# Projection units ahead of the scores in the even slots of attention, on one NeuronCore

## The chip, the cores and the metric

The kernel runs on one core of one Trainium2 chip. The metric is the device time of one execution in microseconds (us). TensorE does the matmuls, VectorE, ScalarE and GpSimd the elementwise work, and SyncE issues the DMAs. Each engine runs its own list of instructions in order; they meet at semaphores.

## The reference, cut to what matters

A gated cross attention and a gated feed-forward layer with quantised weights, for 8 sequences of 100 tokens and a width of 1024:

```python
x = x + tanh(g_xattn) * attn(layernorm(x), ctx, Wq, Wkv_expand, Wout)   # 16 heads of 64, causal
x = x + tanh(g_ffn) * ffn(layernorm(x), w1, w2)                         # 1024 -> 4096 -> 1024

# attn: q = xn @ Wq.T;  k, v = split(ctx @ Wkv_expand.T)
#       softmax(where(causal, q k^T / 8, min)) v @ Wout.T
# ffn:  weights are rounded to -1, 0, 1 times mean(|w|), activations to 8 bits per token, gelu between
```

Only the first 100 rows of the context are read, since the mask is causal.

## The kernel before, in words

Attention is cut into 8 column blocks c of 128 (two heads each) and two halves of four sequences. Its softmax groups are numbered 0 to 31: group g is one head of one block and one half. The program walks through **slots** s, one group each; all four engines have a loop over s, and what they do in a slot is written out by hand.

TensorE, in an even slot s: `scores(s // 2)` (L1228) computes the scores of groups s and s + 1, in two PSUM banks, as two mask matmuls (L1237) and eight small ones (L1243). It waits for the exponentials of groups s - 2 and s - 1, which read the same banks. Then come the slot's **projection units** (`project`, L1194), each into one of three banks in turn: K or V of a block and half (L1210, L1216), Q (L1186, three float16 products per chunk; Q is spread over three slots by `part_of_q`), and M, a product of `ones` with a diagonal that VectorE built of a weight's largest values (L1206), by which every partition gets them. A unit waits until the unit three before it has been read. Then `turn_p` (L1253) transposes the probabilities of group s - 2, and in even slots `weigh_v` (L1266) multiplies them with V.

VectorE, per slot: the reciprocal of the sums of group s - 1 (L963), the minimum over the scores of group s (`least`, L970), clips of rounded weight tiles with even numbers (L901), in odd slots the low half of an attention block (L955), copies of V (L895), `scale` of a weight job (peak from M at L808, powers and factors L812 to L828), `largest` of the next job (L800, and the diagonal L801), `split_lo` (L833), and sums of magnitudes of odd tiles (L907). Weight jobs are the blocks of Wq (2 to 7) and Wout (8 to 15).

ScalarE, per slot: four exponentials (L663), sign steps of odd tiles (L619), copies of K (L612) and Q (L614), the copy of the transposed P (L678), in even slots the attention block (L684), `split_hi` (L603), and sums of magnitudes of even tiles (`abs_tile`, L631). Its copy of K has to be there before the first products of Q in the same slot.

Weight tiles of 512 KB come through four stage buffers (`load_tile`, L427), the magnitudes of w1 in slots 0 to 12, five tiles in two slots: three in an even one, two in an odd one. SyncE loads tile n + 4 once tile n is measured. From slot 15 on the w1 tiles come again, GpSimd rounds them (L517) and VectorE (even) or ScalarE (odd) finish them one slot later.

```python
for s in range(NGROUP + 3):            # TensorE
    if s < NGROUP and s % 2 == 0:
        scores(s // 2)
    for unit in slot_units.get(s, []):
        project(*unit, part_of_q.get((s, unit), range(KC)))
```

Of the kernel before, what the change touches and what calls it, by code (L numbers as in the profile page):

```python
# [35 lines left out]
KC = H // P  # L36
# [12 lines left out]
NTILE = FC  # L49
# [15 lines left out]
def flamingo_layer(nc, x_tok, x_t, ctx_t, wq, wkv, wv, wout, w1, w2, g_attn, g_ffn, out_t):  # L65
    with ExitStack() as ctx:
# [161 lines left out]
        COPIED = {u: sum(reader[v[1]] is reader[u[1]] for v in unit_order[:n + 1]) for n, u in enumerate(unit_order)}  # L228
        HEAD_START = {29: 0, 30: 1, 31: 2}

        def unit_copied(e, unit):
# [47 lines left out]
        def tiles_rounded(s):  # L279

            return [n // (2 * NTILE) * NTILE + n % NTILE for n in tiles_of.get(s, []) if n // NTILE % 2]
# [288 lines left out]
        def _(act):  # L570
# [82 lines left out]
            act.wait_ge(g_in, 32)  # L653
            nc.scalar.activation(gt[:], gates[:], ACT.Tanh).then_inc(gate_done, 1)
            for s in range(NGROUP + 3):
                if s < NGROUP:
                    act.wait_ge(min_done, s + 1)
                    if s >= NSM:
                        act.wait_ge(p_turned, s - NSM + 1)
                    if s >= 2:  # L660
                        act.wait_ge(rcp_done, s - 1)
                    for b in range(HB):
                        last = nc.scalar.activation(sm[:, s % NSM, b, :], bank[3 + s % 2][0:S, b * S:(b + 1) * S],  # L663
                                                    ACT.Exp, bias=least[:, s % 2, b:b + 1], scale=-1.0,
                                                    accum_out=ssum[:, s % 2, b:b + 1])
                    last.then_inc(exp_done, 1)
                for t in tiles_rounded(s - 1):
                    if not by_dve(t):
                        sign_tile(t)
                for unit in slot_units.get(s, []):  # L670
                    if unit[1] in "KQ":
                        copy_unit(*unit)
                if 2 <= s < NGROUP + 2:
                    g = s - 2
# [11 lines left out]
                if s - 2 in job_slot:  # L686
                    split_hi(job_slot[s - 2])
                for n in tiles_of.get(s, []):
                    if n // NTILE % 2 == 0 and not abs_by_dve(n // (2 * NTILE) * NTILE + n % NTILE):
                        abs_tile(n)  # L690

# [87 lines left out]
        def _(dve):  # L779
# [185 lines left out]

            for s in range(NGROUP):
                if s:
                    invert_sums(s - 1)
                dve.wait_ge(scores_done, s + 1)
                nc.vector.tensor_reduce(least[:, s % 2, :],  # L970
                                        bank[3 + s % 2][0:S, 0:HALF].rearrange("p (b k) -> p b k", b=HB),
                                        AX.X, ALU.min).then_inc(min_done, 1)
                for t in tiles_rounded(s - 1):
                    if by_dve(t):
                        clip_tile(t)
                if s >= 5 and s % 2 == 1:
                    attn_low((s - 5) // 2)
# [13 lines left out]
                if s - 3 in job_slot:  # L991
                    split_lo(job_slot[s - 3])
                for n in tiles_of.get(s, []):
                    if n // NTILE % 2 == 0 and abs_by_dve(n // (2 * NTILE) * NTILE + n % NTILE):
                        sum_tile(n)
                if s == MEAN_SLOT - 1:
# [168 lines left out]
        def _(pe):  # L1165
# [235 lines left out]
            project(0, "Q", 1)  # L1401
            for s in range(NGROUP + 3):
                if s < NGROUP and s % 2 == 0:
                    scores(s // 2)
                for unit in slot_units.get(s, []):
                    project(*unit, part_of_q.get((s, unit), range(KC)))
# [80 lines left out]
```

## Time and profile before

| | us |
|---|---|
| median of 3 runs (lowest, highest) | 490.61 (489.98, 492.72) |
| the profiled execution | 490.17 |
| its span | 488.4 |
| busy: TensorE, VectorE, ScalarE, GpSimd | 432.9, 289.2, 261.7, 156.0 |

Busy time is summed over the whole span; it doesn't tell which engine another one waits for. Attention's slots 2 to 31 lie between 59 and 236 us, output projection and feed-forward layer behind them.

### The profile page before, as it was taken

The numbers are of one execution on the slowest core, as the hardware profiler recorded it, in microseconds if no ns is written. First come the engines' busy times: TensorE is split into PE (matmuls) and PEld (weight loads), VectorE is DVE, ScalarE is ACT, GpSimd is POOL, SyncE is SP. The second block draws the span as 40 slices with busy tenths as digits, with TensorE's granted clock in tenths as the row PEclk, the third lists the DMA queues.
The fourth block names the chain that finished last, engine by engine and source line by source line (L and its number), as shares of the span: only waits on it lengthen the run. The fifth ranks groups of instructions, "written<-read, shape, count | busy, mean of one in ns | idle before, by whom it ended". The sixth has DMA issues, their size and how long they took to land.

```text
span 488.4 us, 8053 instructions
## 1 busy us (share of the span) xinstructions
PE 432.9 (89%) x2950; PEld 266.9 (55%) x2950; DVE 289.2 (59%) x600; ACT 261.7 (54%) x584; POOL 156.0 (32%) x144
## 2 busy tenths in 40 slices
PE   0676999997988889879899999999998789999996
PEld 0355575665665657646556665455443356565553
DVE  2587784867879898862222843879787564112211
ACT  3464767767666767865367883677666450000000
POOL 1202021111257777851000002478659650000000
PEclk9998999999999999999999999999999999999999
DMA  7960486887239868679459633549997962200010
GB/s 224 290 252 3 150 284 236 313 280 292 85 132 327 296 210 289 218 238 372 176 172 343 231 117 130 160 148 255 214 206 232 230 126 49 81 34 34 36 53 36
DMA packets 51752, 92.19 MB, mean 189 GB/s; under 512 B 29664, under 2 KB 31712, under 8 KB 51584
## 3 DMA queue, kind: packets, MB, share of 16 engines
q1 hardware_dynamic: 51712, 91.67, 58.8%
q8 instruction: 24, 0.39, 0.3%
q14 instruction: 16, 0.13, 0.1%
HBM read 81.82 MB, written 3.28 MB: 174 GB/s over the span
## 4 chain that ended last, share of the span: by engine, by line
PE 54%; DVE 21%; DMA 7%; ACT 6%; issue 5%; POOL 4%; SPq 2%; ACTq 0%; POOLq 0%; DVEq 0%
PE pair L1186 21%; PE pair L1388 17%; PE pair L1216 4%; PE pair L1351 3%; DMA region_c<-ctx_t 3%; DVE region_w L901 2%; POOL region_i L517 2%; DVE wm L800 2%; PE bank L1266 2%; DVE region_w L833 2%; PE pair L1210 2%; DVE h_part L1066 2%; ACT region_aw L732 2%; POOL region_i L537 2%; DMA stage<-w 2%
## 5 line engine op out<-in xcount | busy, mean ns | idle before, releaser
L1351 PE MATMUL pair<-region_w,region_q 128*128 128x512 fp8e4 (+1 forms) x448 | 88.3, 379 | 1.2 <-ACT region_aw L732 1.1
L517 POOL TENSOR_SCALAR region_i<-stage,wtot 128x1024 int16<-128x1024 f32 x64 | 74.7, 1178 | 46.0 <-DVE region_w L901 26.2
L1186 PE MATMUL pair<-region_x,region_w 128*128 128x400 f16 x384 | 69.0, 333 | 7.2 <-ACT region_h L612 4.8
L553 POOL TENSOR_TENSOR region_q<-region_q,srcp 100x400 f32<-100x400 f32 x32 | 38.1, 1189 | 114.7 <-DVE srcp L963 114.7
L1186 PE MATMUL pair<-region_aw 128*128 128x400 f16 x384 | 66.8, 333 | 3.2 <-DVE region_aw L955 3.2
L1351 PEld LDWEIGHTS pair<-region_w,region_q 128*128 128x128 bf16 (+1 forms) x448 | 38.9, 98 | 46.2 <-ACT region_aw L732 1.8
L1186 PEld LDWEIGHTS pair<-region_x,region_w 128*128 128x128 f16 x384 | 36.6, 98 | 36.4 <-ACT region_h L612 8.4
L1186 PEld LDWEIGHTS pair<-region_aw 128*128 128x128 f16 x384 | 37.1, 98 | 29.8 <-issue 2.1
L631 ACT ACTIVATE region_i<-stage 128x1024 bf16<-128x1024 f32 x45 | 47.7, 1060 | 4.8 <-DMA stage<-w 3.3
L1153 DVE TENSOR_TENSOR region_q<-pair,region_q 128x384 f32<-128x384 f32 (+1 forms) x16 | 9.2, 575 | 62.5 <-PE pair L1388 61.1
L1388 PE MATMUL pair<-region_aw,region_w 128*128 128x416 bf16 x256 | 45.2, 339 | 0.0
L1388 PE MATMUL pair<-region_h,region_w 128*128 128x384 bf16 x256 | 42.3, 326 | 0.0
L1066 DVE TENSOR_REDUCE h_part<-region_aw 128x1 f32<-128x1024 f32 x25 | 30.3, 1214 | 18.3 <-ACT region_aw L732 18.3
L1210 PE MATMUL pair<-region_c,region_w 128*128 128x400 f32 x64 | 25.9, 553 | 17.0 <-DMA region_c<-ctx_t 17.0
L537 POOL TENSOR_SCALAR region_i<-region_aw,row 128x1024 int16<-128x1024 f32 x25 | 31.1, 1257 | 17.2 <-DVE row L1075 9.7
L1388 PEld LDWEIGHTS pair<-region_aw,region_w 128*128 128x128 fp8e4 x256 | 25.0, 98 | 19.9
L732 ACT ACTIVATE region_aw<-pair,row 128x1024 f32<-128x1024 f32 x25 | 27.8, 1112 | 15.0 <-PE pair L1351 15.0
L619 ACT ACTIVATE region_w<-region_i 128x1024 fp8e4<-128x1024 int16 x32 | 33.6, 1061 | 1.6 <-POOL region_i L517 1.6
L1388 PEld LDWEIGHTS pair<-region_h,region_w 128*128 128x128 fp8e4 x256 | 24.8, 98 | 16.1
L663 ACT ACTIVATE region_q<-pair,least 100x100 f32<-100x100 f32 x64 | 21.2, 345 | 16.9 <-DVE least L970 16.9
L1216 PE MATMUL pair<-region_w,region_c 128*100 128x128 f32 x256 | 29.7, 274 | 0.0
L1216 PEld LDWEIGHTS pair<-region_w,region_c 128*100 128x100 f32 x256 | 28.2, 167 | 0.7
(153 smaller groups left out, 657.4 us busy)
## 6 DMA issues: line engine op xcount, KB each, us to landing
stage<-w SPq DMA_DIRECT2D x120, 512.0 KB, 4.5
region_w<-wq SPq DMA_DIRECT2D x8, 512.0 KB, 4.7
region_w<-wout SPq DMA_DIRECT2D x8, 512.0 KB, 5.5
region_w<-x_tok SPq DMA_DIRECT2D x8, 400.0 KB
region_x<-x_t SPq DMA_DIRECT2D x4, 800.0 KB, 6.4
region_w<-wkv SPq DMA_DIRECT2D x8, 256.0 KB, 4.4
out_t<-region_q SPq DMA_DIRECT2D x8, 208.0 KB, 1.9
out_t<-region_q SPq DMA_DIRECT2D x8, 192.0 KB, 1.9
```

Of the source, the lines that this page charges most:

```text
L517: nc.gpsimd.tensor_scalar(wint[:, int_slot(t), :], stage_tile(n), wtot[:, p // 2, 2:3], 0.0, ALU.mult, ALU.add).then_inc(w_int, 1)
L537: nc.gpsimd.tensor_scalar(hint[:, c % 2], h_rows[:, t % 2, c, :], row[:, 8, t:t + 1], 0.0, ALU.mult, ALU.add).then_inc(h_int, 1)
L553: nc.gpsimd.tensor_tensor(sm[:, g % NSM], sm[:, g % NSM], srcp[:, g % 2, :].to_broadcast([S, HB, S]), ALU.mult).then_inc(normed, 1)
L619: nc.scalar.activation(quantised_tile(t), wint[:, int_slot(t), :].rearrange("p (k m) -> p k m", k=KC), ACT.Sign, saturate=False).then_inc( ...
L631: nc.scalar.activation(wint[:, 0, :].bitcast(BF16), stage_tile(n), ACT.Abs, accum_out=wsum[:, p // 2, i:i + 1]).then_inc(abs_done, 1)
L732: nc.scalar.activation(h_rows[:, t % 2, c, :], pair[i % 2][:, :], ACT.Gelu, scale=row[:, 6, t:t + 1])\
L1066: last = nc.vector.tensor_reduce(h_part[:, t % 2, c:c + 1], h_rows[:, t % 2, c, :], AX.X, ALU.max, apply_absolute_value=True)
L1186: last = nc.tensor.matmul(out, wk[a], xk[b], start=(k == first and n == 0), stop=(k == final and n == 2))
L1210: last = nc.tensor.matmul(bank[u % 3][:, 0:HALF], w[:, k, :], ctx_sb[:, k, t], start=(k == 0), stop=(k == LC - 1))
L1216: last = nc.tensor.matmul(bank[u % 3][0:S, b * P:(b + 1) * P], ctx_sb[:, k, n * S:(n + 1) * S], w[:, LC + k, :], start=(k == 0), stop=(k = ...
L1351: last = nc.tensor.matmul(out[g * REST:g * REST + w, :], x, w1_q[:, j:j + 4, kk, :], start=(kk == 0), stop=(kk == KC - 1))
L1388: last = nc.tensor.matmul(bank[(2 + u) % 4][:, 0:(CUT, WIDE)[half]], w2_q[:, o, kk, :], hq[half][:, kk, :], start=(kk == 0), stop=(kk == F ...
```

## The change

`lead(s)` names the first units of an even slot from 2 to 30, up to and with the first of kind K, Q or V (slots without one have no lead). They are M and half a Q in slots 2, 10, 14, 18 and 22, Q alone in 6, 26 and 28, K of the first half in 4 and 8, and M with that K in 12, 16, 20 and 24. In these slots TensorE runs the lead ahead of the scores; ScalarE takes the copy of a leading K, the sign steps and the absolute tiles ahead of the exponentials; VectorE takes clips and tile sums ahead of the minimum. In all slots ScalarE copies K and Q ahead of the sign steps that are left.

```diff
+        def lead(s):
+            units = slot_units.get(s, [])
+            first = [n for n, u in enumerate(units) if u[1] in "KQV"][:1] if 2 <= s < NGROUP and s % 2 == 0 else []
+            return units[:first[0] + 1] if first else []
...
# ScalarE
             for s in range(NGROUP + 3):
+                for unit in lead(s):
+                    if unit[1] == "K":
+                        copy_unit(*unit)
+                if lead(s):
+                    take_tiles(s)
                 if s < NGROUP:
                     act.wait_ge(min_done, s + 1)
...
-                for t in tiles_rounded(s - 1):
-                    if not by_dve(t):
-                        sign_tile(t)
                 for unit in slot_units.get(s, []):
-                    if unit[1] in "KQ":
+                    if unit[1] == "Q" or unit[1] == "K" and unit not in lead(s):
                         copy_unit(*unit)
+                if not lead(s):
+                    for t in tiles_rounded(s - 1):
+                        if not by_dve(t):
+                            sign_tile(t)
...
# VectorE
                 if s:
                     invert_sums(s - 1)
-                dve.wait_ge(scores_done, s + 1)
...
+                if not lead(s):
+                    take_minima(s)
                 for t in tiles_rounded(s - 1):
                     if by_dve(t):
                         clip_tile(t)
+                if lead(s):
+                    sum_tiles(s)
+                    take_minima(s)
...
# TensorE
             for s in range(NGROUP + 3):
+                for unit in lead(s):
+                    project(*unit, part_of_q.get((s, unit), range(KC)))
                 if s < NGROUP and s % 2 == 0:
                     scores(s // 2)
-                for unit in slot_units.get(s, []):
+                for unit in slot_units.get(s, [])[len(lead(s)):]:
                     project(*unit, part_of_q.get((s, unit), range(KC)))
```

TensorE, the head of slot 20 or 24. Before, the last of the scores, then M, four K matmuls (both halves) and the first of Q:

```order
L1243 MATMUL bank<-region_h 100x100
L1206 MATMUL pair<-region_d,ones 128x128
L1210 MATMUL pair<-region_c,region_w 128x400 x4
L1186 MATMUL pair<-region_x,region_w 128x400 x6
L1253 MATMUL bank<-ident,region_q 100x100 x4
```

Now, from the transpose that ends the slot before:

```order
L1286 MATMUL bank<-ident,region_q 100x100 x4
L1239 MATMUL pair<-region_d,ones 128x128
L1243 MATMUL pair<-region_c,region_w 128x400 x2
L1270 MATMUL pair<-region_m,ident_b 100x400
L1270 MATMUL bank<-region_m,ident_b 100x400
```

M and half of K stand ahead of the mask matmuls with which the scores begin.

VectorE, slot 16, from `split_lo` of slot 15 on. Before:

```order
L833 SCALAR_TENSOR_TENSOR region_w<-region_w,ws 128x1024
L963 RECIPROCAL srcp<-ssum 100x4
L970 TENSOR_REDUCE least<-pair 100x4
L901 TENSOR_SCALAR region_w<-region_i 128x1024 x2
L808 TENSOR_REDUCE wg<-pair 128x1
```

Now:

```order
L854 SCALAR_TENSOR_TENSOR region_w<-region_w,ws 128x1024
L984 RECIPROCAL srcp<-ssum 100x4
L922 TENSOR_SCALAR region_w<-region_i 128x1024 x2
L990 TENSOR_REDUCE least<-pair 100x4
L829 TENSOR_REDUCE wg<-pair 128x1
```

The two clips stand ahead of the minimum; the peak of M's product (L829) stays behind it.

ScalarE, from the exponentials of slot 3 to those of slot 4. Before:

```order
L663 ACTIVATE region_q,ssum<-bank,least 100x100 x4
L678 COPY region_q<-bank 100x400
L631 ACTIVATE region_i,wsum<-stage 128x1024
L663 ACTIVATE region_q,ssum<-pair,least 100x100 x4
L612 COPY region_h<-pair 128x400 x2
```

Now:

```order
L682 ACTIVATE region_q,ssum<-bank,least 100x100 x4
L698 COPY region_q<-bank 100x400
L637 ACTIVATE region_i,wsum<-stage 128x1024
L618 COPY region_h<-pair 128x400
L637 ACTIVATE region_i,wsum<-stage 128x1024 x2
L682 ACTIVATE region_q,ssum<-pair,least 100x100 x4
```

Three absolute tiles with one K copy between them stand ahead of the exponentials of slot 4, where there was one tile.

## Rows read from the trace of the kernel before

**Rows 1.** Windows, columns as named in its second line.
```profile
core 0: us, PE busy (x) PEld busy (x) DVE busy (x) ACT busy (x) POOL busy (x), PEclk, DMA share, GB/s
140.00:190.00 50.00, 43.09 (x362) 30.47 (x360) 44.87 (x93) 35.91 (x101) 38.95 (x30) 1.00 0.80 281
236.00:488.00 252.00, 241.30 (x1427) 132.64 (x1427) 122.35 (x252) 107.97 (x138) 71.52 (x64) 1.00 0.51 144
```

**Rows 2.** TensorE's waits, 60 to 260 us: total, times, longest.
```profile
PE pair L1237 <- ACT region_q L663: 6.0, 7, 1.7
PE pair L1206 <- DVE region_d L801: 5.5, 8, 0.8
PE pair L1186 <- ACT region_h L612: 4.8, 5, 1.5
```

**Rows 3.** Timeline of TensorE, slots 18 to 22: start, duration, operation, [idle before].
```profile
155.24 0.46 PE L1206 MATMUL pair<-region_d,ones 128*128 128x128 f32 x2 [0.85 <-DVE region_d L801]
155.54 3.72 PE L1186 MATMUL pair<-region_x,region_w 128*128 128x400 f16 x21
...
166.43 0.46 PE L1206 MATMUL pair<-region_d,ones 128*128 128x128 f32 x2 [0.76 <-DVE region_d L801]
166.72 2.85 PE L1210 MATMUL pair<-region_c,region_w 128*128 128x400 f32 x8
...
180.22 0.46 PE L1206 MATMUL pair<-region_d,ones 128*128 128x128 f32 x2 [0.85 <-DVE region_d L801]
```

**Rows 4.** Timeline of VectorE, slots 17 to 20.
```profile
153.74 1.35 DVE L801 TENSOR_SCALAR region_d<-ident,wm 128x128 f32<-128x128 f32 x1
...
155.56 0.68 DVE L901 TENSOR_SCALAR region_w<-region_i 128x1024 fp8e4<-128x1024 int16 x1
...
161.56 0.63 DVE L955 SCALAR_TENSOR_TENSOR region_aw<-bank,ws,region_aw 128x400 f16<-128x400 f32 x1 [0.72 <-ACT region_aw L684]
162.39 0.69 DVE L895 COPY region_h<-pair 100x512 f32<-100x512 f32 x1 [0.20 <-PE pair L1216]
164.14 0.69 DVE L895 COPY region_h<-pair 100x512 f32<-100x512 f32 x1 [1.05 <-PE pair L1216]
...
167.48 0.54 DVE L970 TENSOR_REDUCE least<-pair 100x4 f32<-100x400 f32 x1
...
170.28 1.85 DVE L827 TENSOR_TENSOR wi<-wi,gt 128x1 f32<-128x1 f32 x1
```

**Rows 5.** Timeline of TensorE, slots 26 to 29.
```profile
200.51 0.34 PE L1237 MATMUL pair<-region_m,ident_b 100*100 100x400 bf16 x1 [1.71 <-ACT region_q L663]
...
210.18 0.34 PE L1237 MATMUL pair<-region_m,ident_b 100*100 100x400 bf16 x1 [1.45 <-ACT region_q L663]
...
218.83 1.34 PE L1186 MATMUL pair<-region_aw 128*128 128x400 f16 x7 [1.90 <-DVE region_aw L955]
```

**Rows 6.** Timeline of VectorE, slot 26.
```profile
201.94 0.57 DVE L970 TENSOR_REDUCE least<-pair 100x4 f32<-100x400 f32 x1 [1.36 <-PE bank L1243]
```

**Rows 7.** Timeline of TensorE: scores of slot 8, transpose in slot 10, M of slot 16.
```profile
92.70 0.34 PE L1237 MATMUL pair<-region_m,ident_b 100*100 100x400 bf16 x1 [0.60 <-ACT region_q L663]
...
109.63 0.51 PE L1253 MATMUL bank<-ident,region_q 100*100 100x100 f32 x4
...
141.45 0.46 PE L1206 MATMUL pair<-region_d,ones 128*128 128x128 f32 x2 [0.76 <-DVE region_d L801]
```

**Rows 8.** Timeline of VectorE, slot 2: behind the sum of tile 3, and tile 7.
```profile
62.02 0.17 DVE L963 RECIPROCAL srcp<-ssum 100x4 f32<-100x4 f32 x1
...
65.86 1.22 DVE L907 TENSOR_REDUCE wsum<-stage 128x1 f32<-128x1024 f32 x1 [0.74 <-DMA stage<-w]
```

**Rows 9.** The chain that ended last, slot 10: start, duration, what.
```profile
105.00 7.51 DMA stage<-w
```

**Rows 10.** Timeline of VectorE, slot 14.
```profile
131.81 0.16 DVE L827 TENSOR_TENSOR wi<-wi,gt 128x1 f32<-128x1 f32 x1
```

**Rows 11.** TensorE before attention: its timeline, then a window with its columns as in rows 1.
```profile
39.67 1.32 PE L1176 MATMUL bank<-ident,region_w 100*128 100x100 f32 x8 [2.52 <-POOL region_w L544]
...
41.00:43.00 2.00, 2.00 (x14) 2.00 (x14) 1.73 (x4) 1.48 (x3) 0.00 (x0) 0.50 0.00 0
```

More of the change, by code:

```diff
@@ L654, in _, with take_tiles @@
             nc.scalar.activation(gt[:], gates[:], ACT.Tanh).then_inc(gate_done, 1)
-            for s in range(NGROUP + 3):
+            def take_tiles(s):
+                for t in tiles_rounded(s - 1):
+                    if not by_dve(t):
+                        sign_tile(t)
+                for n in tiles_of.get(s, []):
+                    if n // NTILE % 2 == 0 and not abs_by_dve(n // (2 * NTILE) * NTILE + n % NTILE):
+                        abs_tile(n)
+            for s in range(NGROUP + 3):
+                for unit in lead(s):
[3 more added lines that the diff above has]
+                    take_tiles(s)
                 if s < NGROUP:
@@ L666, in _ @@
                     last.then_inc(exp_done, 1)
-                for t in tiles_rounded(s - 1):
-                    if not by_dve(t):
-                        sign_tile(t)
                 for unit in slot_units.get(s, []):
-                    if unit[1] in "KQ":
+                    if unit[1] == "Q" or unit[1] == "K" and unit not in lead(s):
                         copy_unit(*unit)
+                if not lead(s):
+                    for t in tiles_rounded(s - 1):
+                        if not by_dve(t):
+                            sign_tile(t)
                 if 2 <= s < NGROUP + 2:
@@ L687, in _ @@
                     split_hi(job_slot[s - 2])
-                for n in tiles_of.get(s, []):
-                    if n // NTILE % 2 == 0 and not abs_by_dve(n // (2 * NTILE) * NTILE + n % NTILE):
-                        abs_tile(n)
+                if not lead(s):
+                    for n in tiles_of.get(s, []):
+                        if n // NTILE % 2 == 0 and not abs_by_dve(n // (2 * NTILE) * NTILE + n % NTILE):
+                            abs_tile(n)
             def centre(n):
@@ L963, in invert_sums, with take_minima @@
                 nc.vector.reciprocal(srcp[:, g % 2, :], ssum[:, g % 2, :]).then_inc(rcp_done, 1)
-            for s in range(NGROUP):
-                if s:
-                    invert_sums(s - 1)
+            def take_minima(s):
                 dve.wait_ge(scores_done, s + 1)
@@ L972, in _, with sum_tiles @@
                                         AX.X, ALU.min).then_inc(min_done, 1)
+            def sum_tiles(s):
+                for n in tiles_of.get(s, []):
+                    if n // NTILE % 2 == 0 and abs_by_dve(n // (2 * NTILE) * NTILE + n % NTILE):
+                        sum_tile(n)
+            for s in range(NGROUP):
+                if s:
+                    invert_sums(s - 1)
+                if not lead(s):
+                    take_minima(s)
                 for t in tiles_rounded(s - 1):
@@ L992, in _ @@
                     split_lo(job_slot[s - 3])
-                for n in tiles_of.get(s, []):
-                    if n // NTILE % 2 == 0 and abs_by_dve(n // (2 * NTILE) * NTILE + n % NTILE):
-                        sum_tile(n)
+                if not lead(s):
+                    sum_tiles(s)
                 if s == MEAN_SLOT - 1:
```

## The prediction

> **What bounds the kernel now.** I read busy time by stage first. TensorE is the busiest engine from the end of attention on, 241.30 of 252 us, but from 140 to 190 us VectorE is busy 44.87 of 50 us and TensorE 43.09 [rows 1]. Then the waits of TensorE between 60 and 260 us: 6.0 us ahead of scores for exponentials, 4.8 us ahead of the first Q products for a copy of K, 5.5 us ahead of the small product M for VectorE's diagonal (L801) [rows 2]. The first two are those that a unit ahead of the scores can cover. The timeline of slots 18 to 22 shows how the third arises: M of slot 18 starts at 155.24, 0.15 us after L801's end (153.74 + 1.35 [rows 4]), with the scores of that slot already run ahead of it; the next such M are at 166.43 and 180.22 [rows 3]. On VectorE the same stretch is nearly gapless [rows 4]: copy of V, largest (L800, L801), split, minimum, two clips, peak and scales. So in slots 16 to 24 the pace is a loop through VectorE and TensorE of 180.22 - 155.24 = 24.98 us per four slots, with 0.72 + 0.20 + 1.05 = 1.97 us of idle VectorE in it [rows 4]; 23.0 us are work.
>
> **The cost, part by part.** No arithmetic is added or removed. Units, tiles, copies and minima change places; no DMA is moved on SyncE, but what SyncE waits for comes at other times.
>
> *Slots 16 to 24.* Before, scores and minimum of an even slot needed nothing of that slot; VectorE took the minimum at once, then had the peak from M ready. Now the scores stand behind M and a unit, and M stands behind VectorE's largest of the slot before. VectorE, when it has delivered the diagonal, can only clip until the scores are there. Slot 18, on VectorE from the start of M: M 0.30, the 21 products 3.72, scores until the minimum can start 1.43 (201.94 - 200.51) [rows 3, 5, 6]: the minimum starts 5.4 us after M, where it started before M. Then minimum 0.46 and what VectorE has up to the copy of V's second half: 164.14 - 155.56 = 8.58, less 1.97 idle, less the clip of 0.60 that now lies in the wait, 6.0. Sum 11.9 from M to that copy, against 8.90 before [rows 3, 4]: **+3.0**. TensorE alone would be at that copy in 0.15 + 8.90 + 1.4 = 10.4 (its old way, with the scores put in), so VectorE ends last. Slot 20: M 0.29, half of K's 2.85, scores 1.43: the minimum starts 3.15 after M, before it was 167.48 - 166.43 = 1.05; two clips of 1.20 move into that wait: **+0.9**. The K copy ahead of exponentials takes away the wait for K [rows 2], but VectorE still ends last, so it buys nothing here. Per loop +3.9; two loops, M of slot 16 (141.45 [rows 7]) to M of slot 24: **+7.8 us**.
>
> *Slots 2 to 16.* In slot 2, M waits for VectorE in both orders; before, scores filled that wait, now they come after the unit: +1.4, the time of scores. That is given back by slot 6, where the first waits for exponentials and a K copy [rows 2] are covered. But weight tiles now meet four buffers in a burst: two at the end of an odd slot, three at the head of the next, so the last of three lands in the buffer that the first of the odd slot has just freed. The nearest row: a sum ended at 62.02, SyncE loaded its buffer again, the next sum in it began at 65.86: 3.85 us [rows 8]; the longest piece of this kind on the chain is 7.51 us from 105.00 [rows 9], with other loads ahead of it. I take 3.85, since in the new order those others are landed. In slot 6 the second sum then starts near 88.05 and the minimum follows at 89.2; exponentials 1.3, Q, P and attention copies 1.35, split 1.05, exponentials 1.3 put the scores of slot 8 at 94.9, where they ran at 92.70 [rows 7] with the K unit (1.4) still to do: +0.8. In slot 8 ScalarE's second absolute tile ends near 101.5, its exponentials at 102.8, the attention copy at 104.15, so VectorE finds the peak of weight job 4 only near 105.2: Q's first product in slot 9 waits for it 1.8 us, M of slot 10 another 1.4 us, and that unit with its scores ends near 112.7 against 109.63 [rows 7]: +3.1. Slots 12 to 15 have M waits of 0.5 to 2 us where scores used to stand, and lose the K wait: M of slot 16 comes at 144.25 against 141.45: **+2.8 us** for this part, with all four loads at 3.85. Bounds: without any such wait I get -1.0 in place of +2.8; at 7.5 each, 4 x 3.7 = 15 more.
>
> *Slots 24 to 31.* Scores of slots 26 and 28 waited 1.71 and 1.45 us for exponentials [rows 5]. The unit put ahead covers both: -0.7 (the chain from M of slot 24 reaches the scores at its start + 10.0, against + 9.1 before, but Q's 1.65 us are then done) and -1.35. Late next: the wait of 1.90 at 218.83 for the low half of attention [rows 5]; now exponentials of slot 28 stand on ScalarE just ahead of the P and attention copies, so it grows by 1.35. After slot 31 nothing changes, and TensorE is busy 241.30 of 252 us [rows 1]: a shift there goes through to the end.
>
> Sum: 2.8 + 7.8 - 0.7 - 1.35 + 1.35 = **+9.9 us**. The profiled execution took 490.17 us, so 500.1; it lies 0.44 under the median of the runs. I say 500. About 0.5% is what a measurement of this kernel can tell from no change.
>
> One size in this rests on how VectorE and GpSimd meet: L827 took 1.85 us at 170.28 and L801 1.35 at 153.74 [rows 4], where L827 took 0.16 before GpSimd began to round [rows 10]; by the same measure L801 has 1.1 too much, and with two smaller cases such excess is some 3.8 us per loop. I keep it as it is. If the new order took all of it out, two loops would be 7.6 us shorter; if it doubled, as much longer.
>
> **The rivals.**
> *Faster: TensorE sets the pace.* If VectorE had slack, so that M never waited and no tile was late, the waits for exponentials and for K would go, 6.0 + 4.8 = 10.8 us: 479. It decides from the point where VectorE's work per loop, 24.98 - 1.97 = 23.0, plus its new idle time (4.8 in slot 18, 0.8 in slot 20) stays under TensorE's, the same 24.98 less waits of some 3 us: VectorE would need 6 to 7 us less work in the loop [rows 4]. For it: from slot 4 to 8 VectorE is not full. 0.08.
> *Loads do not bite.* SyncE's queue frees earlier, since tiles are measured earlier. The first part is then -1.0, the time 496. 0.15.
> *Loads are late.* At 7.5 us in two to four places: 508 to 515. 0.1.
> *The clock falls in the new waits.* TensorE would wait 1.4 to 3.5 us ahead of M in slots 10 to 24. In this trace, a wait of 2.52 us ended at 39.67, and the granted clock was 0.50 from 41 to 43 us [rows 11], the lower of the two levels (1.2 of 2.4 GHz). Against it: after waits up to 1.90 in attention [rows 5] the clock stayed at 1.00, as from 140 to 190 us [rows 1]. Two to three us at half clock lose 1.0 to 1.5 us, in up to eight slots: 508 to 512. 0.12. The Trainium skill, TensorE: Matmul & The Clock Gate (HAM oscillation — how this bites in real kernels), holds that idle gaps between bursts of matmuls bring the array back to half rate each time anew. That speaks against this change; by it the time would be that of this rival, by the waits in attention so far it would be 500.
> *No visible change.* Loads do not bite and the excess of VectorE goes: 9.9 - 3.8 - 7.6 = -1.5, 489. 0.05.
> My forecast keeps 0.5.
>
> **Numbers.** Predicted 500 us. From 492, which takes in 496 and half of the excess gone, to 512, which takes in the clock and two late loads. Faster by over 0.5%: 0.08; within 0.5%: 0.07, from the last rival and the edge of the second; slower: 0.85.
>
> **What would show it.** In the profile of the changed kernel: TensorE's wait for exponentials ahead of scores near 0 and for the K copy near 0; its wait ahead of M for VectorE's diagonal from 5.5 up to 15 us or more; VectorE's wait for scores ahead of minima (little before) some 5 us in slots 18 and 22; the M of slots 16, 20 and 24 28.8 us apart; a wait for a stage load ahead of the last sum of slots 6 and 10. Wrong: if loops stay at 25 us the VectorE argument falls; if sums and absolute tiles never wait for a load, the second part does; if the granted clock shows 0.5 in attention, the clock rival holds.

## The result, and the profile after

The changed kernel takes 501.23 us, the median of 4 runs (498.83 to 504.12), beside 491.67 us for the kernel before (4 runs, 489.98 to 493.00): ratio 1.0199, 95% interval 1.0129 to 1.0269. It is slower, and whether by more or less than 2% the interval leaves open. Timed again on another occasion beside kernels of the experiments it was 501.28 against 491.90: 1.0212 (1.0160 to 1.0263). Medians here are of all executions; ratios leave out those over 1.5% above the fastest of the same kernel.

| profiled execution | before | after |
|---|---|---|
| its time | 490.17 | 502.36 |
| its span | 488.4 | 500.6 |
| mean granted clock of TensorE | 0.995 | 0.976 |
| busy: TensorE, VectorE | 432.9, 289.2 | 441.7, 289.9 |

The medians differ by 9.6 us, the two profiled executions by 12.2. Positions below are of the latter. Line numbers have moved: M is L1239 (was L1206), K L1243 (L1210), Q and output projection L1219 (L1186), the mask L1270 (L1237), scores L1276 (L1243), the largest L821 (L800), its diagonal L822 (L801), powers L848 (L827), minimum L990 (L970), clip L922 (L901), sum L928 (L907), exponentials L682 (L663), absolute tile L637 (L631).

TensorE's waits from 60 to 270 us, after the change:

```profile
PE pair L1239 <- DVE region_d L822: 15.9, 8, 3.2
PE pair L1219 <- DVE region_aw L976: 4.3, 2, 2.9
PE pair L1239 <- DVE region_d L864: 2.2, 1, 2.2
...
PE pair L1270 <- ACT region_q L682: 1.3, 1, 1.3
PE pair L1219 <- DVE wg L829: 0.5, 1, 0.5
```

Against [rows 2], the waits that the change went for are gone: 6.0 us for exponentials became 1.3, and 4.8 us for the copy of K has no line any more. The wait for VectorE's diagonal went from 5.5 to 15.9 us. On VectorE, in the same stretch:

```profile
DVE least L990 <- PE bank L1276: 21.6, 6, 5.8
...
DVE wsum L928 <- DMA stage<-w: 8.8, 6, 2.7
```

and the same two before:

```profile
DVE least L970 <- PE bank L1243: 8.7, 6, 3.6
...
DVE wsum L907 <- DMA stage<-w: 8.0, 5, 2.3
```

The minimum now waits 21.6 us for scores instead of 8.7. The sums wait for loads about as long as before, but some of them now stand ahead of a minimum. ScalarE's absolute tiles wait longer for loads, first after, then before:

```profile
ACT region_i L637 <- DMA stage<-w: 13.3, 9, 4.0
```
```profile
ACT region_i L631 <- DMA stage<-w: 3.3, 6, 1.3
```

The two engines wait for each other in turn: TensorE with M for VectorE's largest, then VectorE with the minimum for the scores behind M and its unit. TensorE's timeline at M of slots 12, 16, 18, 20, 22 and 24, with what follows M of slot 20:

```profile
121.42 0.46 PE L1239 MATMUL pair<-region_d,ones 128*128 128x128 f32 x2 [3.18 <-DVE region_d L822]
...
146.45 0.46 PE L1239 MATMUL pair<-region_d,ones 128*128 128x128 f32 x2 [2.77 <-DVE region_d L822]
...
160.31 0.46 PE L1239 MATMUL pair<-region_d,ones 128*128 128x128 f32 x2 [1.00 <-DVE region_d L822]
...
173.99 0.46 PE L1239 MATMUL pair<-region_d,ones 128*128 128x128 f32 x2 [3.12 <-DVE region_d L822]
174.29 2.53 PE L1243 MATMUL pair<-region_c,region_w 128*128 128x400 f32 x4
176.61 0.54 PE L1270 MATMUL pair<-region_m,ident_b 100*100 100x400 bf16 x1
...
187.86 0.46 PE L1239 MATMUL pair<-region_d,ones 128*128 128x128 f32 x2 [1.00 <-DVE region_d L822]
...
201.54 0.46 PE L1239 MATMUL pair<-region_d,ones 128*128 128x128 f32 x2 [3.12 <-DVE region_d L822]
```

M of slot 16 comes 5.0 us later than in [rows 7] (146.45 against 141.45). From there to M of slot 24 it is 201.54 - 146.45 = 55.09 us, two loops of 27.55, where two of 24.98 were before: 5.1 more. Of a loop's 2.57, slots 18 to 20 take 2.49 (13.68 against 11.19 [rows 3]) and slots 20 to 22 take 0.08 (13.87 against 13.79). VectorE, at the heads of slots 18 and 20:

```profile
160.17 0.66 DVE L922 TENSOR_SCALAR region_w<-region_i 128x1024 fp8e4<-128x1024 int16 x1
165.58 0.57 DVE L990 TENSOR_REDUCE least<-pair 100x4 f32<-100x400 f32 x1 [4.74 <-PE bank L1276]
...
167.21 0.16 DVE L848 TENSOR_TENSOR wi<-wi,gt 128x1 f32<-128x1 f32 x1
...
170.23 1.28 DVE L916 COPY region_h<-pair 100x512 f32<-100x512 f32 x2
171.43 1.21 DVE L821 TENSOR_REDUCE wm<-region_w 128x1 f32<-128x1024 f32 x1
172.67 1.17 DVE L822 TENSOR_SCALAR region_d<-ident,wm 128x128 f32<-128x128 f32 x1
173.76 1.27 DVE L854 SCALAR_TENSOR_TENSOR region_w<-region_w,ws 128x1024 f16<-128x1024 f32 x1
174.96 0.17 DVE L984 RECIPROCAL srcp<-ssum 100x4 f32<-100x4 f32 x1
175.05 4.11 DVE L922 TENSOR_SCALAR region_w<-region_i 128x1024 fp8e4<-128x1024 int16 x2
179.07 0.55 DVE L990 TENSOR_REDUCE least<-pair 100x4 f32<-100x400 f32 x1
```

In slot 18 VectorE has one clip to do and then nothing for 4.74 us, in a stretch that had 1.97 us of idle time in four slots [rows 4]. In slot 20 nothing is idle, but the two clips in front of the minimum take 4.11 us. Before, they took 1.29:

```profile
167.94 1.29 DVE L901 TENSOR_SCALAR region_w<-region_i 128x1024 fp8e4<-128x1024 int16 x2
```

Behind M of slot 24 the last heads of attention:

```profile
213.28 0.33 PE L1270 MATMUL pair<-region_m,ident_b 100*100 100x400 bf16 x1
...
223.89 0.33 PE L1270 MATMUL pair<-region_m,ident_b 100*100 100x400 bf16 x1
...
229.51 5.24 PE L1219 MATMUL pair<-region_aw 128*128 128x400 f16 x21 [2.92 <-DVE region_aw L976]
...
241.10 3.73 PE L1219 MATMUL pair<-region_aw 128*128 128x400 f16 x21
```

Scores of slots 26 and 28 no longer wait (they did for 1.71 and 1.45 us [rows 5]). The first output projection starts 10.7 us later than in [rows 5], after a wait of 2.92 us instead of 1.90, and its 21 products take 5.24 us where 3.71 was their time before; from there to the end it stays 12.2 us later.

### The profile page after: what moved, and what is told of

Read it like the earlier page. It is cut to its first block, busy times and chain, and to the rows that moved or that the text cites. A ratio compares the mean times of both kernels' runs of the same rounds, so it can differ in the third digit from the quotient of the medians.

```text
span 500.6 us, 8053 instructions
## 1 busy us (share of the span) xinstructions
PE 441.7 (88%) x2950; PEld 270.4 (54%) x2950; DVE 289.9 (58%) x600; ACT 260.1 (52%) x584; POOL 151.4 (30%) x144
## 4 chain that ended last, share of the span: by engine, by line
PE 51%; DVE 24%; ACT 8%; DMA 6%; issue 5%; POOL 4%; SPq 1%; ACTq 0%; DVEq 0%; POOLq 0%
PE pair L1219 20%; PE pair L1421 16%; DVE region_w L922 3%; PE pair L1384 3%; DMA region_c<-ctx_t 3%; PE pair L1243 3%; PE pair L1249 3%; DVE wm L821 2%; DMA stage<-w 2%; DVE h_part L1099 2%; ACT region_q L682 2%; POOL region_i L543 2%; ACT region_aw L753 2%; PE pair L1276 2%; POOL region_i L523 2%
## 5 line engine op out<-in xcount | busy, mean ns | idle before, releaser
L1219 PE MATMUL pair<-region_x,region_w 128*128 128x400 f16 x384 | 72.4, 344 | 2.2 <-DVE region_x L908 1.7
L559 POOL TENSOR_TENSOR region_q<-region_q,srcp 100x400 f32<-100x400 f32 x32 | 33.3, 1042 | 134.7 <-DVE srcp L984 134.7
L1219 PE MATMUL pair<-region_aw 128*128 128x400 f16 x384 | 68.3, 338 | 4.3 <-DVE region_aw L976 4.3
L637 ACT ACTIVATE region_i<-stage 128x1024 bf16<-128x1024 f32 x45 | 48.0, 1067 | 17.8 <-DMA stage<-w 16.5
L1219 PEld LDWEIGHTS pair<-region_x,region_w 128*128 128x128 f16 x384 | 38.4, 101 | 32.0 <-issue 6.7
L1219 PEld LDWEIGHTS pair<-region_aw 128*128 128x128 f16 x384 | 37.5, 99 | 31.9 <-issue 4.8
L1186 DVE TENSOR_TENSOR region_q<-pair,region_q 128x384 f32<-128x384 f32 (+1 forms) x16 | 9.2, 575 | 62.5 <-PE pair L1421 61.1
L1243 PE MATMUL pair<-region_c,region_w 128*128 128x400 f32 x64 | 29.7, 600 | 17.0 <-DMA region_c<-ctx_t 17.0
L625 ACT ACTIVATE region_w<-region_i 128x1024 fp8e4<-128x1024 int16 x32 | 33.6, 1062 | 3.0 <-POOL region_i L523 3.0
L682 ACT ACTIVATE region_q<-pair,least 100x100 f32<-100x100 f32 x64 | 21.2, 345 | 25.4 <-DVE least L990 25.4
L922 DVE TENSOR_SCALAR region_w<-region_i 128x1024 fp8e4<-128x1024 int16 x32 | 32.7, 1030 | 2.1 <-POOL region_i L523 2.0
L1249 PE MATMUL pair<-region_w,region_c 128*100 128x128 f32 x256 | 31.4, 283 | 0.0
```

The source lines that it names most:

```text
L625: nc.scalar.activation(quantised_tile(t), wint[:, int_slot(t), :].rearrange("p (k m) -> p k m", k=KC), ACT.Sign, saturate=False).then_inc( ...
L637: nc.scalar.activation(wint[:, 0, :].bitcast(BF16), stage_tile(n), ACT.Abs, accum_out=wsum[:, p // 2, i:i + 1]).then_inc(abs_done, 1)
L922: nc.vector.tensor_scalar(quantised_tile(t), wint[:, int_slot(t), :].rearrange("p (k m) -> p k m", k=KC), 1.0, -1.0, ALU.min, ALU.max, sat ...
L1219: last = nc.tensor.matmul(out, wk[a], xk[b], start=(k == first and n == 0), stop=(k == final and n == 2))
L1243: last = nc.tensor.matmul(bank[u % 3][:, 0:HALF], w[:, k, :], ctx_sb[:, k, t], start=(k == 0), stop=(k == LC - 1))
L1249: last = nc.tensor.matmul(bank[u % 3][0:S, b * P:(b + 1) * P], ctx_sb[:, k, n * S:(n + 1) * S], w[:, LC + k, :], start=(k == 0), stop=(k = ...
```

## The experiments

For these, `lead(s)` was split in three: `pe_lead` for TensorE's order, `k_lead` for ScalarE's early K copy, `tiles_lead` for the clips, sums, sign steps and absolute tiles ahead. A diff shows what differs from the changed kernel; runs against "before" are of the same chip occasion.

**1. TensorE's lead alone** (K and Q copies early too, all tiles in their old place).

```diff
         def tiles_lead(s):
-            return lead(s)
+            return []
```

> The change without its move of weight tiles: TensorE runs the lead ahead of the scores, ScalarE copies a leading K ahead of the exponentials and K and Q ahead of sign steps, but clips, sums, sign steps and absolute tiles stand where they stood before the change. Theory (M behind VectorE is the main cost, late loads the second): the waits for stage loads ahead of exponentials and minima go, so M of slot 16 comes at 141 to 142 us, not 146.45; the loop of slots 16 to 24 stays at 27 to 29 us; the time is 496 to 498. Rival A (the tile moves carry the whole loss): 486 to 491, no loss left. Rival B (the tile moves cost nothing): 501 as the change.

Measured: 510.55 us against 489.75, ratio 1.0422 (1.0372 to 1.0473). The expectation fell, and so did both rivals. VectorE's wait for scores (60 to 270 us), then M of slot 20 on TensorE:

```profile
DVE least L1002 <- PE bank L1288: 55.6, 13, 6.1
```
```profile
177.68 0.46 PE L1251 MATMUL pair<-region_d,ones 128*128 128x128 f32 x2 [4.73 <-DVE region_d L834]
```

VectorE waits 55.6 us for scores instead of 21.6, because what could fill that time now stands behind the minimum; M waits 4.73 us instead of 3.12, and the M of slots 16, 20 and 24 are 29.9 and 30.0 us apart (147.80, 177.68, 207.68). So moving the tiles is what keeps the loss of the lead at 10 us. M of slot 16 was expected at 141 to 142 and came at 147.80, although the sums wait only 1.5 us for loads here: without late loads it is as late as in the change.

**2. Tiles alone** (TensorE's order and all copies of before).

```diff
         def pe_lead(s):
-            return lead(s)
+            return []
         def k_lead(s):
-            return lead(s)
+            return []
 # ScalarE: sign steps ahead of the copies of K and Q again
```

> The kernel before, with the tile moves of the change alone (clips and sums ahead of the minimum, sign steps and absolute tiles ahead of the exponentials in the slots that have a lead); TensorE's order and the K and Q copies are those of before. Theory: the bursts of five tiles over four buffers make exponentials of slots 4, 6, 8 and 10 late, and TensorE's waits ahead of scores grow by 1 to 3 us each: 494 to 498. In slots 16 to 24 little changes. Rival (loads are not late, only the order of units costs): 489 to 492.

Measured: 512.04 us, ratio 1.0439 (1.0378 to 1.0499); the size was missed by far. TensorE's wait for a K copy and a clip pair of VectorE:

```profile
PE pair L1231 <- ACT region_h L630: 15.5, 5, 4.4
```
```profile
178.54 4.11 DVE L934 TENSOR_SCALAR region_w<-region_i 128x1024 fp8e4<-128x1024 int16 x2
```

Clips ahead make the minimum late, the exponentials with it, and the copy of K stands behind them on ScalarE: TensorE waits 15.5 us for it, where it was 4.8 [rows 2]. That these waits are most of the cost was tested next.

**3. Tiles with the early copies** (as 2, but K and Q copied ahead of the sign steps, K of a lead ahead of the exponentials).

```diff
         def pe_lead(s):
-            return lead(s)
+            return []
```

> The tile moves of the change with all its copies (a leading K ahead of tiles and exponentials, K and Q ahead of sign steps), but TensorE in the order of before. Theory (the tile moves cost so much alone since the K copy stood behind the late exponentials, 15.5 us of TensorE's waits): that wait shrinks to under 4 us, and the time is 10 us or more under the tile moves alone: 494 to 501. Rival (the late minima and exponentials themselves cost it): 505 to 512.

Measured: 496.76 us against 489.93, ratio 1.0142 (1.0091 to 1.0193), 15 us under experiment 2. TensorE has no wait for a K copy any more, and this is left:

```profile
PE pair L1251 <- DVE region_d L834: 9.6, 6, 3.2
PE pair L1282 <- ACT region_q L694: 6.8, 4, 2.3
```

Its M of slots 16, 20 and 24 are 26.92 us apart (145.32, 172.24, 199.16): 1.9 us more per loop, without any unit ahead of scores. So tiles ahead of minima and exponentials, with the K copies that go with them, cost by themselves. In the change the loop is only 0.6 us longer than here (27.55).

**4. The early K and Q copies alone.**

```diff
         def pe_lead(s):
-            return lead(s)
+            return []
 # the same for k_lead and tiles_lead
```

> The kernel before, with the copies of K and Q ahead of the sign steps and nothing else of the change. Theory (VectorE sets the pace of slots 16 to 24, so the K copy is off the path there): the wait of TensorE for K (L1186 behind the copy, 4.8 us in five waits) shrinks by about 1 us in each of slots 16 and 20, but the time stays within 0.3% of the kernel before. Rival (the waits for K are on the path): 2 to 3 us faster.

Measured: 487.55 us (12 runs) against 489.75 (17), ratio 0.9970 (0.9944 to 0.9997): a small gain, at the edge of the 0.3% that was expected and within the 2 to 3 us of the rival. The wait for the K copy is 3.0 us instead of 4.8, and the M of slots 16, 20 and 24 are 24.12 and 24.09 us apart (139.48, 163.60, 187.69) instead of 24.98. So the K copy was on the path there, by about 0.9 us per loop.

**5. and 6. Filler products while M waits.** Unused products of `ones` with `ident` stand ahead of the wait of M in slots 2, 12, 16, 20 and 24, so that TensorE stays busy.

```diff
                 elif kind == "M":
+                    for _ in range({NJOB: 9, 9: 13, 11: 11, 13: 13, 15: 13}.get(c, 0)):
+                        nc.tensor.matmul(bank[u % 3][:, 2 * P:3 * P], ones[:], ident[:], start=True, stop=True)
                     pe.wait_ge(peaks_made
```

> The change, with 9 to 13 extra float32 products of two constants, 128 columns each, ahead of M in slots 2, 12, 16, 20 and 24, into a part of M's bank that nobody reads; they lie in the wait for VectorE's diagonal, so TensorE doesn't idle there. Theory (the clock falls after these waits, but VectorE mostly ends last there): the granted clock stays at 1.00 from 60 to 205 us, K and scores behind M take 1.5 and 1.1 us again; the time falls by only 1 to 3 us against the change (498 to 500), most of it from slot 2, where Q and scores follow M on the path. Rival A (the clock is the loss): 493 to 496. Rival B (the clock does not follow these waits): same clock and time as the change.

> The filled kernel once more, for a profile of it. Theory (the clock falls in the wait for M, but VectorE ends last there): granted clock 1.00 from 60 to 205 us; the half of K behind M takes 1.5 us, where the change took 2.3 to 2.8; the minima of slots 16, 20 and 24 start within 0.5 us of where they start in the change, counted from M; the time is within 2 us of the changed kernel. Rival (the clock is a large part of the loss): 4 us or more under the changed kernel.

Measured: 502.01 us, ratio 1.0252 (1.0210 to 1.0295); the second time 501.34 us, 1.0217 (1.0170 to 1.0264), beside the changed kernel with 501.28. The profile read is that of the second. The same stretch (columns as in rows 1), first of the changed kernel, then with the filler:

```profile
146.00:205.00 59.00, 50.08 (x364) 33.78 (x364) 48.33 (x97) 36.37 (x101) 36.20 (x31) 0.92 0.71 254
```
```profile
146.00:205.00 59.00, 53.09 (x434) 38.44 (x432) 48.33 (x96) 37.31 (x102) 37.13 (x31) 1.00 0.70 251
```

The granted clock is 1.00 instead of 0.92, VectorE's busy time is the same 48.33, the loops are the same 27.55 us (145.21, 172.77, 200.32), and the time is the same: the 1 to 3 us that were expected didn't show. The clock in slots 16 to 24 is not on the path: VectorE is. In slot 2 it is, for a while: counted from the first scores, M of slot 5 comes 1.3 us earlier than in experiment 7, M of slot 16 still 0.5.

**7. The changed kernel again**, for the comparison on one occasion: no edit.

> The changed kernel once more, beside the next three on the same chip. Both theories: 500 to 503 us, 1.02 of the kernel before; M of slots 16, 20 and 24 27.5 us apart.

Measured: 501.28 us, ratio 1.0212 (1.0160 to 1.0263).

**8. The third tile of a burst measured late.** In slots 2 to 10 only two of the even slot's three tiles are taken ahead, the third at the slot's end, as before.

```diff
+        def third(s):
+            tiles = tiles_of.get(s, [])
+            return tiles[-1] if s < 12 and s % 2 == 0 and len(tiles) == 3 else None
...
+            # ScalarE's abs_tile and VectorE's sum of third(s) after the slot's other work
```

> The change, but the last of the three weight tiles of slots 2, 4, 6, 8 and 10 (the one whose buffer was freed last) is measured where it was before the change, at the end of its slot; the other two stay ahead. Theory of late loads: exponentials of slots 4 and 8 and minima of slots 6 and 10 no longer wait 1.8 to 2.7 us for a load; M of slot 10 comes 2 to 3 us earlier and M of slot 16 1 to 3 us; the time is 498 to 500. Rival (in these slots too M behind VectorE ends last, and a tile at the slot's end stands in its way): M of slot 16 at the same time or later, 501 to 504.

Measured: 495.97 us, ratio 1.0116 (1.0065 to 1.0167), 5.3 us under the changed kernel of the same occasion. In the changed kernel the last sums of slots 6 and 10 had waited for a load (and ScalarE's last absolute tiles of slots 4 and 8, 2.27 and 1.77 us):

```profile
89.17 1.22 DVE L928 TENSOR_REDUCE wsum<-stage 128x1 f32<-128x1024 f32 x1 [2.35 <-DMA stage<-w]
90.31 0.56 DVE L990 TENSOR_REDUCE least<-pair 100x4 f32<-100x400 f32 x1
...
96.17 0.34 PE L1270 MATMUL pair<-region_m,ident_b 100*100 100x400 bf16 x1 [1.32 <-ACT region_q L682]
...
113.45 1.22 DVE L928 TENSOR_REDUCE wsum<-stage 128x1 f32<-128x1024 f32 x1 [2.66 <-DMA stage<-w]
```

Here the minimum of slot 6 waits behind the sum that waits for its load, the exponentials behind the minimum, and the scores of slot 8 behind those. With the third tile late, M of slots 16 and 24 on TensorE:

```profile
139.59 0.46 PE L1258 MATMUL pair<-region_d,ones 128*128 128x128 f32 x2 [2.77 <-DVE region_d L839]
...
195.15 0.46 PE L1258 MATMUL pair<-region_d,ones 128*128 128x128 f32 x2 [3.12 <-DVE region_d L839]
```

The first scores come at times that differ by 1.7 us between the next four executions, so M of slot 16 is measured from them: 90.3 us here, 95.5 in experiment 7, 96.4 in the profile after, 91.6 before. The third tile ahead is 5.2 us of it; the two loops stay long (55.56 us). Not all of the 5.2 us is waiting for loads: the edit also takes the tile's own 1.1 to 1.2 us from ahead of exponentials or minimum, and 1.7 us are there by M of slot 5 already, behind a stretch (62 to 64 us) in which the granted clock was 1.00 here and 0.70 in experiment 7.

**9. VectorE's largest ahead of its copies of V**, in slots 11, 15, 19 and 23, in the changed kernel.

```diff
+                early = s in job_slot and any(u[1] == "V" for u in slot_units.get(s, []))
+                if early:
+                    largest(job_slot[s])
                 for c, kind, half in slot_units.get(s, []):
                     if kind == "V":
                         copy_v(c, half)
```

> The change, with VectorE's largest of slots 11, 15, 19 and 23 (the maxima that M waits for) ahead of its two copies of V instead of behind them. Theory (M behind VectorE's largest is on the path): M of slots 12, 16, 20 and 24 comes 1.2 us earlier in its loop, TensorE's wait of 3.1 us there becomes 1.9; the time falls by 3 to 5 us against the change, to 496 to 498. Rival (the path runs through VectorE's total work, whose order doesn't matter): same time as the change.

Measured: 502.31 us, ratio 1.0233 (1.0189 to 1.0277): no gain. M of slot 12 waits 1.01 us instead of 2.23 in experiment 7, and M of slot 16 comes 2.8 us earlier than there (0.65 of it at M of slot 10 already, ahead of the first edited slot), but all of it is given back in the loops, 29.96 and 28.73 us. The M behind that of slot 16 now waits 3.64 us for its diagonal (151.34) instead of 0.19. The theory fell; that the copies of V, which now stand in front of the next largest, take the gain back is argued from this wait, not shown.

**10. The same edit in the kernel before** (as 9, with all leads and early copies off).

> The kernel before, with VectorE's largest of slots 11, 15, 19 and 23 ahead of the copies of V, nothing of the change. Theory (in that loop VectorE idles 1.97 us, mostly for V): the work fills the wait for V, M comes 1 us earlier in each, 0.993 to 0.998 of the kernel before. Rival (as in the changed kernel with the same edit, its blocked steps move with GpSimd and eat it): 1.00.

Measured: 488.87 us (12 runs) against 489.93 (23), ratio 0.9961 (0.9925 to 0.9996): within what was expected, and at the edge of what can be told.

**11. A lead only where no M stands in it**: slots 4, 6, 8, 26 and 28; tiles in their old place.

```diff
         def pe_lead(s):
-            return lead(s)
+            return lead(s) if lead(s) and lead(s)[0][1] != "M" else []
 # the same for k_lead; tiles_lead returns []
```

> Leads only where no M stands at their head (slots 4, 6, 8, 26 and 28), tiles, clips and sums where they were before the change, K and Q copies ahead of sign steps. Theory (the loss is M ahead of scores; without M the unit fills the waits for exponentials and K): waits ahead of the scores of slots 6, 8, 26 and 28 go, slots 16 to 24 run as with the copies alone; 1 to 2 us faster than the copies alone: 0.992 to 0.997 of the kernel before. Rival (any unit ahead of scores makes VectorE and ScalarE late): slower than the copies alone, 1.00 or more.

Measured: 486.74 us (12 runs) against 489.93, ratio 0.9935 (0.9904 to 0.9966): faster, by 0.65%. This kernel differs from that of experiment 1 only in the leads that begin with an M (and the K copies that go with them), and its M of slots 16, 20 and 24 are 24.13 and 25.78 us apart (139.30, 163.43, 189.21) where they were 29.9 and 30.0 there. That the leads it keeps gain anything beyond the early copies is not shown: the interval overlaps with that of experiment 4, and against it M of slot 16 comes 1.9 us earlier (89.1 against 91.0 from the first scores) while the two loops are 1.7 us longer.

**12. The same with the tiles of those slots ahead**, the third tile of slots 4, 6 and 8 late as in experiment 8.

> As the kernel with leads without M, and in those five slots tiles are measured ahead of minima and exponentials, but for the third tile of slots 4, 6 and 8, which stays at the slot's end. Theory: the two tiles lie in the wait for the scores, and slots 4 to 8 gain 1 us more: 0.990 to 0.995 of the kernel before. Rival: tiles ahead of exponentials hold them up, slower than without.

Measured: 485.39 us (6 runs), ratio 0.9895 (0.9852 to 0.9937): the fastest kernel here, 16 us under the change. Its lead over experiment 11 is within the intervals. M of slots 16 and 24:

```profile
139.58 0.46 PE L1258 MATMUL pair<-region_d,ones 128*128 128x128 f32 x2 [0.76 <-DVE region_d L839]
...
189.49 0.49 PE L1258 MATMUL pair<-region_d,ones 128*128 128x128 f32 x2
```

49.91 us for two loops, as before (49.96): with neither M ahead of scores nor tiles ahead of minima in slots 16 to 24, the loops are no longer than they were. Experiment 3 had M behind the scores too, and 26.92 us per loop.

## Why the prediction held, and where its terms missed

**The sum.** Predicted +9.9 us; the medians differ by 9.6, the profiled executions by 12.2. The total is better than its terms: each missed by 2 to 3 us, one of them in the opposite direction. That it came so close to 9.6 is in part luck. The last column is of the changed kernel's second profile (experiment 7), counted from the first scores; it shows how far such terms move between executions.

| term | predicted | measured | in experiment 7 |
|---|---|---|---|
| slots 2 to 16 | +2.8 | +5.0 | +3.9 |
| two loops, 16 to 24 | +7.8 | +5.1 | +5.2 |
| behind M of slot 24 | -0.7 | +2.1 | +1.6 |

**What bounds it, and the mechanism.** Held in the main. The loop through VectorE's largest, M and the minimum sets the pace of slots 16 to 24: experiments 5 and 6 fill TensorE's wait and change nothing, experiment 1 takes VectorE's filling work away and the loops grow to 30, and experiment 11, without the M ahead but else the same, has 24.1 and 25.8. But M ahead of the scores is not the only cause. The prediction took clips ahead of the minimum as filling for a wait, free of cost; experiment 3 has them (with the copies) and no unit ahead, and its loops are 26.92 us. The parts don't add up: 4.2% for the lead alone, 1.4% for tiles with copies, 2.1% for both. How the change's own loss divides between them is open.

**Slots 16 to 24.** The step that said +3.0 in slot 18 measured +2.49: M to minimum took 5.27 us (5.4 predicted), with 4.74 idle. Behind the minimum it is less exact than it looks. The second copy of V begins some 10.6 us after M (an estimate: halfway through the pair at 170.23), not 11.9, since L848 takes 0.16 where L827 took 0.76 (157.29) and the next clip 0.68 where it took 1.06; and 0.88 comes back at the diagonal, 1.17 at 172.67 where it was 0.29. The +0.9 of slot 20 measured 0.08. The step "two clips of 1.20 move into that wait" was mis-sized: the second of them is stopped until GpSimd has ended its two roundings, so the minimum starts 5.08 us after M, not 3.15. In return the two excesses that the prediction kept "as it is" went: L827, 1.85 at 170.28 [rows 4], is 0.16 as L848 at 180.68, and the diagonal of slot 21 is 0.29. That balances: 4.03 later at the minimum, less 1.20 for the clips done, less 1.69 and 1.07 of excess, is 0.07. The excess was not lost, it moved from one operation to another. And the early K copy, which "buys nothing here", gave 0.9 us per loop by itself (experiment 4).

**Slots 2 to 16.** Up to slot 10 the account was right in its total: scores of slot 8 at 96.17 (94.9 predicted), M of slot 10 with a wait of 1.34 (1.4 predicted), Q of slot 9 with 0.54 instead of 1.8, and the transpose behind the scores of slot 10 at 112.84, where the prediction had that unit and its scores end near 112.7. The miss of 2.2 us lies behind it. From there to M of slot 16 it took 33.6 us, where 31.8 were before and nearly the same was predicted. Two sizes failed there. The last sum of slot 10 began 4.80 us after the end of slot 9's sum, where 3.85 was taken (in slot 6 it was 3.82). And "M waits of 0.5 to 2 us" in slots 12 to 15 were up to 3.18 (121.42; 2.23 in experiment 7). The prediction put the loads at 3.8 us in all; experiment 8 gave 5.3 in the time and 5.2 at M of slot 16, with the reservations named there, and left M of slot 16 1.3 us earlier than before (-1.0 predicted). The rival in which loads do not bite is excluded by the waits of 2.35 and 2.66 us right ahead of the minima of slots 6 and 10, and by the sign of the first term.

**Behind slot 24.** The waits for exponentials went as predicted, and the wait for the low half of attention grew by 1.0 (1.35 predicted). Two things were missed. Slot 24 has the same stopped clips as slot 20, so its minimum too is 5.08 us after M. And the slower clock, below, is 1.5 us by the two timelines.

**The clock rival.** Its sign came, its time (508 to 512) did not. In a window of slot 20 (columns as in rows 1) after M's wait of 3.12 us:

```profile
176.00:178.00 2.00, 2.00 (x10) 0.95 (x10) 2.00 (x1) 1.14 (x2) 2.00 (x3) 0.50 0.86 342
```

The granted clock is 0.50, the lower of the two levels, and the four K products take 2.53 us where those of slot 12 took 1.51. The Trainium skill, TensorE: Matmul & The Clock Gate (HAM oscillation — how this bites in real kernels), says that gaps between bursts put the array back to half rate each time. This case's trace agrees after the waits of 2.18 to 3.12 us ahead of M in slots 2, 16, 20 and 24, but not after the longest, the 3.18 us ahead of M of slot 12:

```profile
122.00:124.00 2.00, 2.00 (x16) 1.14 (x16) 2.00 (x4) 1.51 (x4) 0.24 (x1) 1.00 0.20 61
```

In price the rival failed where M waits in slots 16 to 24: with the clock kept at 1.00 from 146 to 205 us the kernel takes the same time, because the wait for VectorE absorbs what the clock costs. Only behind the wait of 2.92 us at 229.51, where TensorE is the busiest engine to the end, do the 21 products take 5.24 instead of 3.71 us, and all that follows is 1.5 us later. No run filled that wait, so this price is read from the two timelines, not shown by an edit.

**The faster rival.** Its point of decision, VectorE needing 6 to 7 us less work per loop, wasn't reached. Where no M is in the lead (slots 4 to 8, 26, 28) a restricted change is a gain, in experiments 11 and 12. Of this the early copies are a part (0.9970 alone); what the leads add is seen ahead of slot 16 (1.9 us) and not behind slot 24, where experiment 11 takes 297.9 us from M of slot 24 to the end and the kernel before 297.0.

## What to carry to other kernels

Before work is put ahead of a wait on an in-order engine, ask what that work waits for itself: a unit with a wait of its own carries it to everything that stood in front, and the engine that it waits for may then wait in turn for what was displaced. Apply such a reordering place by place, by the presence of that dependency, rather than everywhere, and time its parts both alone and together: here the lead alone lost 4.2%, the tiles alone 4.4%, and both together with the copies 2.1%. When work is gathered into a burst, count the buffers: five tiles over four buffers put waits for loads ahead of the minima here, where the same sums had stood at the end of their slots.

## What the runs showed of the hardware that was not expected

**A clip of VectorE can stand still until GpSimd's queue has a gap.** GpSimd's timeline in slot 20 of the changed kernel:

```profile
175.21 1.20 POOL L559 TENSOR_TENSOR region_q<-region_q,srcp 100x400 f32<-100x400 f32 x1 [1.44 <-DVE srcp L984]
176.39 2.21 POOL L523 TENSOR_SCALAR region_i<-stage,wtot 128x1024 int16<-128x1024 f32 x2
```

The three instructions follow each other without a gap to 178.60, and VectorE's pair of clips, begun at 175.05, ends at 179.16: 0.6 us, the length of one clip, behind that. One clip thus took about 3.5 us. The same holds of the diagonal: 1.17 us at 172.67, to 173.84, where GpSimd's row before it (170.47, three roundings of 3.30 us together) ends at 173.77. Others are not touched: the reduction L821 at 171.43 took its usual 1.21 us in the midst of the same three roundings. So such a stop lasts not one instruction of GpSimd but the train of them, and it meets only some of VectorE's operations. Nor does every clip that meets GpSimd stand still. In slot 19 one began while GpSimd's multiplication was under way and took its usual time; the multiplication took 1.69 us, where others of its kind take 0.85 (161.78):

```profile
169.09 0.68 DVE L922 TENSOR_SCALAR region_w<-region_i 128x1024 fp8e4<-128x1024 int16 x1
```
```profile
168.80 1.69 POOL L559 TENSOR_TENSOR region_q<-region_q,srcp 100x400 f32<-100x400 f32 x1 [3.97 <-DVE srcp L984]
```

What decides which of the two waits, no run here shows. The Trainium skill, Advanced Engine Details and Errata (VectorE Performance Modes, Mode Summary), says that VectorE's second port to SBUF is shared with GpSimd, and that GpSimd's instructions and VectorE's two-port modes block each other. The trace agrees that the two hold each other up, with 4.11 us for two clips against 1.29 for the pair in slot 20 of the kernel before (167.94); in which mode a clip runs, it doesn't show. In experiments 2 and 3 the pairs of clips took the same 4.11 us in each of slots 16, 20 and 24 (within 0.01).

**A clock that falls and costs nothing, and one that costs.** After M's waits in slots 16, 20 and 24 the granted clock was 0.50 (148 to 150, 176 to 178, 203 to 205 us), 0.92 in the mean from 146 to 205 us, at no cost in time. After one wait of 2.92 us near the end of attention the products behind it took 1.5 us more.

**The length of a wait alone doesn't tell whether the clock falls.** Behind M's wait of 2.18 us in slot 2 the 21 products of Q took 5.39 us in the changed kernel and 3.72 in experiment 8, with a granted clock of 0.50 and 1.00 from 62 to 64 us. A wait of 1.90 us ahead of the first output projection left the clock at 1.00 in the kernel before (218 to 224 us); the same wait in experiment 3 did not. The 21 products, before and in experiment 3:

```profile
218.83 3.71 PE L1186 MATMUL pair<-region_aw 128*128 128x400 f16 x21 [1.90 <-DVE region_aw L955]
```
```profile
228.55 5.39 PE L1231 MATMUL pair<-region_aw 128*128 128x400 f16 x21 [1.90 <-DVE region_aw L988]
```
